# Graph layer with FFN: pulls by TensorE every 16 steps, five directly fetched chunks per layer

## The diff under test

`PERIOD` is 16 instead of 20: `PEC` becomes 23, 39, ... 311, 19 chunks per layer and not 15, and the 20 matmuls of a pull lie in 14 steps and not 18. `SPP` is 60 instead of 54: `SPC` becomes 61, 121, 181, 241, 301, five chunks and not six. GpSimd gathers the rest, 309 chunks per layer and not 312.

```diff
-PERIOD = 20
+PERIOD = 16
 PULL_STEPS = PERIOD - 2
 PEC = list(range(PERIOD + 7, NCH - 6, PERIOD))
 NPE = len(PEC)
...
-SPP = 54
+SPP = 60
 SPC = [SPP * (i + 1) + 1 for i in range((NCH - 2) // SPP)]
```

## The computation

```python
def _rgcn_layer(x, W, self_w, b, src, dst, edge_type, num_nodes):
    xW = jnp.einsum('ni,rio->rno', x, W)
    msg = xW[edge_type, src]
    agg = jax.ops.segment_sum(msg, dst, num_segments=num_nodes)
    return agg + x @ self_w + b
...
h = jax.nn.relu(_rgcn_layer(x, W1, self_w1, b1, src, dst, edge_type, N_NODES))
out = _rgcn_layer(h, W2, self_w2, b2, src, dst, edge_type, N_NODES)
...
x = x + gnn(layernorm(x)); x = x + ffn(layernorm(x)[None])[0]
```

## Where the time went without the edit

| | |
|---|---|
| time, median of 3 runs | 1010.71 us |
| profiled execution: time / span | 1011.34 us / 1009.4 us |
| PE, DVE, POOL, ACT busy | 752.7, 702.9, 682.7, 416.2 us |
| granted TensorE clock over the span | 0.885 |
| gathers of layer 0 / layer 1 | 43 to 436 us / 461 to 853 us |
| TensorE's wait for rows fetched by SyncE | 12.8 us in 4 waits, all in layer 0 |

### One profiled run, no edit

The page is one execution under the profiler, slowest core; times in us unless marked ns, Lnnn a source line. Parts: engine busy times, 40 slices in busy tenths (PEclk is TensorE's granted clock), DMA queues, the critical chain, the costliest instruction groups (busy, mean ns, idle before and its releaser), DMA issues.

```text
span 1009.4 us, 23843 instructions
## 1 busy us (share of the span) xinstructions
PE 752.7 (75%) x6511; PEld 508.5 (50%) x6511; DVE 702.9 (70%) x1822; ACT 416.2 (41%) x739; POOL 682.7 (68%) x728
## 2 busy tenths in 40 slices
PE   0067787888787887754887787887877787669995
PEld 0035554555455554653454554555554455526675
DVE  6675777666666567533578787777777776559887
ACT  5243445533443334322234443444434434365530
POOL 4477777777777777725777777777777776048660
PEclk9997988888879789876589999889898898879998
DMA  4636433443444443412333333333333333020011
GB/s 133 217 112 207 113 112 113 113 118 112 113 118 114 112 114 112 118 51 77 108 109 108 108 108 108 107 109 108 107 108 108 108 108 95 2 95 1 21 35 48
DMA packets 52764, 103.15 MB, mean 102 GB/s; under 512 B 12923, under 2 KB 32655, under 8 KB 52623
## 3 DMA queue, kind: packets, MB, share of 16 engines
q0 software_dynamic: 29952, 81.83, 28.5%
q1 hardware_dynamic: 21120, 18.19, 5.8%
q10 hardware_dynamic: 1550, 1.51, 0.5%
HBM read 93.80 MB, written 7.68 MB: 101 GB/s over the span
## 4 chain that ended last, share of the span: by engine, by line
PE 33%; SPq 17%; DVE 15%; issue 13%; POOL 10%; DMA 8%; ACT 3%; DVEq 1%; POOLq 0%; ACTq 0%
PE plin L918 12%; SPq L486 12%; POOL ring L609 10%; PE pchunk L986 5%; PE pull L875 5%; DMA ring<-h,idx 3%; DVE agg L1313 3%; DVE stage L1193 3%; SPq L481 3%; PE pchunk L1027 3%; ACT phi L700 2%; DMA ring<-lnx,idx 2%; DVE hots L1237 1%; PE plin L911 1%; PE phi L1044 1%
## 5 line engine op out<-in xcount | busy, mean ns | idle before, releaser
L609 POOL DMA_INDIRECT ring<-h,idx x312 | 298.3, 956 | 119.1 <-issue 68.9
L609 POOL DMA_INDIRECT ring<-lnx,idx x312 | 298.6, 957 | 103.1 <-issue 77.2
L986 PE MATMUL pchunk<-onehot,ring 128*128 128x96 f16 x2616 | 237.7, 220 | 164.9 <-DMA ring<-lnx,idx 58.5
L1313 DVE TENSOR_TENSOR agg<-agg,pchunk 128x192 f32 x666 | 234.2, 352 | 179.6 <-PE pchunk L986 142.6
L986 PEld LDWEIGHTS pchunk<-onehot,ring 128*128 128x128 f16 x2616 | 175.4, 104 | 272.4 <-DMA ring<-lnx,idx 87.6
L918 PE MATMUL plin<-W,stage 128*128 128x256 f16 (+2 forms) x1920 | 281.0, 288 | 10.7 <-DVE stage L1193 10.7
L918 PEld LDWEIGHTS plin<-W,stage 128*128 128x128 f16 (+2 forms) x1920 | 198.0, 106 | 68.1 <-issue 21.5
L1193 DVE TENSOR_TENSOR stage<-phi,stage 128x512 f16<-128x512 f32 (+1 forms) x152 | 103.9, 684 | 60.4 <-ACT phi L700 59.2
L700 ACT ACTIVATE phi<-agg 128x512 f32<-128x512 f32 (+1 forms) x152 | 89.3, 587 | 88.3 <-DVE stage L1193 88.3
L875 PE MATMUL pull<-h_rows,hots 128*128 128x512 f16 x300 | 121.1, 421 | 0.5 <-DVE hots L1237 0.4
L875 PE MATMUL pull<-ln_rows,hots 128*128 128x512 f16 x300 | 120.6, 419 | 0.6 <-DVE hots L1237 0.5
(11 more groups left out here) (177 smaller groups left out, 723.6 us busy)
## 6 DMA issues: line engine op xcount, KB each, us to landing
sp_rows<-lnx SPq DMA_DIRECT2D x768, 1.0 KB
sp_rows<-h SPq DMA_DIRECT2D x768, 1.0 KB
ring<-lnx,idx POOLq DMA_INDIRECT x312
ring<-h,idx POOLq DMA_INDIRECT x312
turned<-in_L_gnn_W SPq DMA_DIRECT2D x2, 2048.0 KB, 9.6
h<-h_rows SPq DMA_DIRECT2D x18, 128.0 KB
out_rows<-ring SPq DMA_DIRECT2D x18, 128.0 KB, 2.4
lnx<-ln_rows SPq DMA_DIRECT2D x2, 1024.0 KB
```

The costliest lines, as they stand in the source:

```text
L609: eng.indirect_dma_start(out=gath[g % GR], out_offset=None, in_=table[L][:, :], in_offset=bass.IndirectOffsetOnAxis(ap=idx[:, c:c + 1], ax ...
L986: ins = eng.matmul(pchunk[g % SR][:, h * SC:(h + 1) * SC], rows[:, part * D + h * P:part * D + (h + 1) * P], hot, start=(part == 0), stop= ...
L1313: eng.tensor_tensor(to, to, pchunk[g % SR][:, 0:KT * SC].rearrange("p (h r n) -> p h r n", h=KT, r=R), ALU.add).then_inc(chunk_add, 1)
```

## Measured

Change in run time: +5.0%.

The kernel with the change takes 1061.22 us (median of 4 runs, 1058.53 to 1064.09) against 1010.99 us before: 1.0502 times as long, 95% interval 1.0459 to 1.0545. (Ratios and intervals here are formed from the single runs and differ from the quotient of the two medians by up to 0.0012.) The profiled execution has a span of 1058.1 us at a granted TensorE clock of 0.894, no lower than the 0.885 of before.

The account below looks back on a forecast made before the run. It took GpSimd's gathers to bound layer 0, and TensorE and VectorE in turn the second half of layer 1. 1010.7 us less 3.5 us in layer 0 plus 8 us in layer 1 gave 1015 us, range 1003 to 1027 us.

Parts of the forecast that it names:

- the list of costs: Per layer: three gathers fewer, 3.8 us earlier; four more pulls, 34 us TensorE and 14 us VectorE; 128 row fetches less.
- GpSimd's gathers set the earliest end of a layer: Each layer: 312 gathers, one every 1.26 us without real pause; three fewer end the last gather 3.8 us earlier.
- layer 0 has room for the added work: Layer 0: added work fits into TensorE's waits for gathered rows and SyncE's; the layer ends about 3.5 us earlier.
- about 8 us of the added work lie on the path in layer 1: Layer 1, second half: of two more pulls' 17 us on TensorE, about half delays the end; the rest hides or overlaps.
- The forecast of 1015 us: Whole kernel: 1010.7 - 3.5 + 8 = 1015 us, range 1003 to 1027 us; chance of over 0.5% slower 0.42.
- The size of the added work: Each layer: 80 more matmuls of 0.42 us, 34 us of TensorE; 20 comparisons of 0.68 us, 14 us of VectorE.
- the clock falls with the added matmuls: Both layers: TensorE's granted clock drops from 0.885, both become bound by TensorE, 1025 us; no chance of its own given.
- The other rival: Both layers: pulls hide in waits for VectorE, each layer ends 3.8 us earlier, 1003 us; no chance of its own given.

## Looking back

### Why the prediction was wrong

**The main cause.** The change takes PERIOD from 20 to 16, and with it squeezes the 20 matmuls of each pull from 18 steps into 14, while VectorE's five comparisons keep their distance of 3 steps. They were 3, 3, 4, 4 and 5 steps ahead of the matmuls that read them and are now 3, 2, 2, 2 and 1. TensorE waits 112.3 us for comparisons where it waited 0.9 us. With the comparisons laid 2 steps apart (the lead given back: 3, 3, 4, 5 and 5 steps), and all else as changed, the kernel took 1010.23 us and not 1061.22 us; the kernel before took 1009.03 us beside it.

**The step that failed** is the list of costs. The prediction priced fewer gathers, more matmuls and comparisons, and fewer fetches. That the 20 matmuls of a pull move from 18 steps into 14 was in the description of the change, but it got no term in the sum and no place among the rivals: it was put at nothing without a reason. The rows of pulls of before showed 0.5 and 0.6 us of idle time in front of them; that wait was small because of leads of 3 to 5 steps. With only the squeeze in the kernel before, and no more pulls than before, the time was 1034.36 us, 1.0239 times that of before.

**The step that GpSimd's gathers set the earliest end of a layer, and three of them less bring 3.8 us** held in layer 0 once the lead was back: the gathers of layer 0 then took 387.9 us and not 392.5 us, 4.6 us less. In the kernel after, the gathers of layer 0 took 399.4 us, since GpSimd waited for free ring slots.

**The step that layer 0 has room for the added work in its waits for gathers and for SyncE's rows** was right for the work, by the 387.9 us. That room did not take up the waits for comparisons: over both layers only 62.2 of the 109.7 us that they grew by replaced waits for additions and gathered rows. Against the kernel with the lead given back, the kernel with the change needed 22.0 us more up to the first gather of layer 1, and 27.8 us more from there to the last gather.

**The step that about 8 us of the added work lie on the path in layer 1** was close. With the lead back, the gathers of layer 1 took 397.9 us and not 392.2 us, 5.7 us more with three fewer of them, and TensorE waited only 1.8 us for gathered rows from 500 us on. That kernel ran at a higher granted clock (0.908 against 0.885), so what the work would cost at the clock of before is not known. The stretch after the last gather was 161.3 us and not 156.2 us, and between 157.0 and 159.6 us in the other kernels tried. Why it is longer was not tried.

**The forecast of 1015 us** is 5 us above what the change costs with the lead given back. That it comes so near is in part luck: a gain between the layers (17.8 us from the last gather to the next layer's first, and not 25.2 us) and a loss of 5.1 us behind the last gather are both missing in it and nearly cancel. As to the gain: with five fetched chunks and nothing else changed the kernel took 1005.78 us, 0.9957 times, and the stretch between the layers' gathers fell from 25.2 to 17.9 us. The sixth fetched chunk stood eight chunks before the end of the layer, and TensorE waited 6.18 us for its rows until 436.5 us. That this placing is the reason is read from the trace and not tested by itself.

**The size of the added work** was too large. 80 more matmuls at 0.42 us each were put at 34 us per layer. The busy time of all pulls in both layers is 241.7 us before (clock 0.885), 283.9 us with the change (0.894) and 273.8 us with the lead back (0.908): 42 or 32 us more for both layers together, part of the difference being the clock. The mean duration of one matmul counts time that overlaps with the next: in the timeline of the kernel after, one pull matmul starts at 588.25 us with a recorded duration of 0.39 us, and the chunk matmul behind it starts at 588.47 us.

**The rivals named.** That the clock falls with the added matmuls did not come about: the granted clock was 0.894 with the change and 0.885 before, and 0.908 to 0.933 over the runs with the lead given back. Some of the loss does stand in the profile as busy time: the same matmuls took TensorE 785.4 us with the change, at 0.894, and 775.1 us with the lead given back, at 0.908, so about 10 of the 49.8 us of difference go with the clock and 39.5 us are idle time. In the kernel with the change the granted clock was 1.00 from 585 to 598 us, behind a stall of 2.40 us it was 0.58 from 599 to 603 us (a mean between the levels of 1.2 and 2.4 GHz), and then 1.00 again. That the stalls lower the clock was not tested by itself, and the runs do not all point that way: with only the last comparison moved, TensorE waited 56.0 us for comparisons at a granted clock of 0.918 over the span and was busy for 766.9 us, and that kernel still took 1029.06 us. So the clock is not the main cause. The other rival, both layers at GpSimd's pace and 1003 us, holds for layer 0 alone, and only with the lead given back.

The Trainium skill says in "PSUM — Partial Sum Buffer", section "Engine vs sequencer instructions", that VectorE's queue is strictly first in, first out and that matmuls start and complete in program order. The trace agrees: the comparison started at 597.52 us, right behind two splits of a finished tile and an addition that were ahead of it, and the matmuls behind the stalled pull did not overtake it in its 2.40 us of waiting.

Left open: whether the lead could be had with another number of additions in flight. The kernel has three `pchunk` banks, so before the matmuls of chunk c TensorE waits for the addition of chunk c-3. In VectorE's list a comparison with a lead of 4 steps stands ahead of that addition, and one with a lead of 3 right behind it. That a lead of 3 is the border for this reason fits the waits (2.7 us behind a lead of 3, 13.6 us and more behind 2, in the kernel with the change; with the lead given back 2.6 us, all behind the first comparison), but the number of banks was not changed.

### What to carry to other kernels

When a constant changes, list every expression that reads it, and for each producer and consumer on different engines write down the lead in steps before and after. A wait that is near zero in the trace of before may be so only because of that lead. Compare the lead with the number of steps that the engines may drift apart (three banks here): below it, the consumer stood idle here although neither engine was busy for more than 74% of the span. If more work must go into fewer steps, move the producers too: one character here (`2 * j` for `3 * j` in the steps of the comparisons) was worth 51 us.

### What the runs showed of the hardware

Mean duration times count overstates matmuls that follow each other. 600 pull matmuls at 0.42 us are 252 us, while the busy time of their groups is 241.7 us, and 160 more of them added 42 us (0.26 us each) with the change, at a granted clock of 0.894, and 32 us (0.20 us each) with the lead given back, at 0.908; the clock of before was 0.885. The Trainium skill notes in "Perfetto Trace Analysis", section "Tensor Engine Instruction (MATMUL, LD_WEIGHTS)", that the end of a matmul in a profile is estimated and not observed. The trace agrees in that starts lie 0.22 us apart where 0.39 us are recorded, from 604.89 to 605.11 us at a granted clock of 1.00. In the slower stretch from 599 to 603 us one pull matmul is recorded with 0.63 us, and the next instruction starts 0.42 us behind it:

```profile
600.11 0.63 PE L875 MATMUL pull<-h_rows,hots 128*128 128x512 f16 x1
600.53 1.49 PE L918 MATMUL plin<-W,stage 128*128 128x256 f16 x6
...
604.89 0.39 PE L875 MATMUL pull<-h_rows,hots 100*128 100x512 f16 x1
605.11 0.82 PE L918 MATMUL plin<-W,stage 128*128 128x256 f16 x6
```

For added work on TensorE, go by the distance of starts, or by busy time at an equal clock.
